# Attention loop: values split by rows of blocks, second scores weighed ahead of the division, one loop without prologue

## What was changed

`value` is split by rows of blocks and may be issued in up to four pieces. In even heads PE issues them among `spread`, `turn_qk` and `mask`; in odd heads the rows 3 and 2 come behind the part x of the next head's scores, and the turn of their sums moves into the next head. On PE `turn_y` serves the head before last where it served the last one, and `project` stands behind the part y of the scores. On DVE the second scores (part y) of the next head are weighed ahead of the division, rope is split in two around the weighing of z, and the sums of squares move behind `largest`. ACT takes its work in another order, POOL no longer waits for `topped` before it normalises, and each engine has one loop body with guards in place of a prologue and an epilogue.

```diff
...
 OUT_GROUP = 2
+VALUE_PART = {0: "x", 1: "y", 3: "y", 2: "z"}
 SCORE_PARTS = {"x": (0, S, (0,)), "y": (S, S, (1, 3)), "z": (2 * S, 2 * P, (2,))}
...
-    def group_at(h):
-        first = h - 1 - OUT_GROUP
-        return first if first >= 0 and first % OUT_GROUP == 0 else None
+    def there(h):
+        return 0 <= h < heads
+    def group(h):
+        return there(h) and h % OUT_GROUP == 0
...
+                def add_qk(h):
                     c["rope_ab"].wait(dve, h + 1)
...
-                rope(0)
-                weigh(0, "x")
-                for h in range(heads):
-                    weigh(h, "y")
-                    weigh(h, "z")
-                    if group_at(h) is not None:
-                        add_group(group_at(h))
-                    if h >= 1:
+                for h in range(-1, heads + 2):
+                    if there(h + 1):
+                        rope(h + 1)
+                    if there(h):
+                        weigh(h, "z")
+                    if there(h + 1):
+                        add_qk(h + 1)
+                    if group(h - 3):
+                        add_group(h - 3)
+                    if there(h):
+                        largest(h)
+                    if there(h - 1):
                         sum_squares(h - 1)
-                    if h + 1 < heads:
-                        rope(h + 1)
-                    largest(h)
-                    read_top(h)
-                    if h + 1 < heads:
+                    if there(h):
+                        read_top(h)
+                    if there(h + 1):
                         weigh(h + 1, "x")
-                    divide(h)
-                sum_squares(heads - 1)
-                add_group(heads - OUT_GROUP)
+                        weigh(h + 1, "y")
+                    if there(h):
+                        divide(h)
...
                     c["rstd_ready"].wait(pool, h + 1)
-                    c["topped"].wait(pool, min(h + 2, heads))
                     both = y[h % 2][:, :, :, :].rearrange("p t u d -> p (t u) d")
...
-                keep_v(0)
-                decay_off(0)
-                decay_diagonal(0)
-                keep_qk(0)
-                for h in range(heads):
-                    square(h, "x")
-                    if h >= 1:
+                for h in range(-1, heads + 2):
+                    if there(h):
+                        square(h, "x")
+                        square(h, "y")
+                    if there(h - 2):
+                        keep_y(h - 2)
+                    if there(h - 1):
                         square_y(h - 1)
-                    square(h, "y")
-                    square(h, "z")
-                    if h + 1 < heads:
+                    if there(h + 1):
+                        keep_v(h + 1)
+                    if there(h):
+                        square(h, "z")
+                    if there(h + 1):
                         decay_off(h + 1)
-                        keep_v(h + 1)
-                    keep_o(h)
-                    if h + 1 < heads:
+                        keep_qk(h + 1)
                         decay_diagonal(h + 1)
-                        keep_qk(h + 1)
-                    if h >= 1:
-                        keep_y(h - 1)
-                square_y(heads - 1)
-                keep_y(heads - 1)
+                    if there(h):
+                        keep_o(h)
...
-                def value(h):
-                    c["v_ready"].wait(pe, h + 1)
-                    c["y_raw"].wait(pe, h)
-                    c["added"].wait(pe, groups_before(h))
-                    for i, part in ((0, "x"), (1, "y"), (3, "y"), (2, "z")):
+                def value(h, parts):
+                    if 0 in parts:
+                        c["v_ready"].wait(pe, h + 1)
+                        c["y_raw"].wait(pe, h)
+                        c["added"].wait(pe, groups_before(h))
+                    for i in parts:
+                        part = VALUE_PART[i]
                         c[f"squared_{part}"].wait(pe, h + 1)
...
                                              skip_group_check=True)
-                    c["valued"].by(last)
+                    if 2 in parts:
+                        c["valued"].by(last)
...
                     c["y_copied"].wait(pe, first + OUT_GROUP)
-                    c["y_raw"].wait(pe, h)
+                    c["y_raw"].wait(pe, min(h, heads))
                     for k in range(OUT_GROUP):
...
-                project(0)
-                spread(0)
-                mask(0)
-                turn_qk(0)
-                score(0, "x")
-                for h in range(heads):
-                    score(h, "y")
-                    score(h, "z")
-                    if group_at(h) is not None:
-                        output_group(group_at(h), h)
-                    if h + 1 < heads:
-                        project(h + 1)
-                        spread(h + 1)
-                    value(h)
-                    if h + 1 < heads:
-                        mask(h + 1)
-                    turn_o(h)
-                    if h + 1 < heads:
-                        turn_qk(h + 1)
-                    turn_top(h)
-                    if h + 1 < heads:
-                        score(h + 1, "x")
-                    if h >= 1:
-                        turn_y(h - 1)
-                turn_y(heads - 1)
-                output_group(heads - OUT_GROUP, heads)
+                for h in range(-1, heads + 2):
+                    if there(h):
+                        score(h, "y")
+                    if h % 2 == 0:
+                        if there(h - 1):
+                            turn_o(h - 1)
+                        if there(h + 1):
+                            project(h + 1)
+                        if there(h):
+                            score(h, "z")
+                        if there(h - 2):
+                            turn_y(h - 2)
+                        if there(h):
+                            value(h, (0, 1))
+                        if there(h + 1):
+                            spread(h + 1)
+                        if there(h):
+                            value(h, (3,))
+                        if there(h + 1):
+                            turn_qk(h + 1)
+                        if there(h):
+                            value(h, (2,))
+                        if there(h + 1):
+                            mask(h + 1)
+                        if there(h):
+                            turn_top(h)
+                        if there(h + 1):
+                            score(h + 1, "x")
+                        if there(h):
+                            turn_o(h)
+                    else:
+                        if there(h + 1):
+                            project(h + 1)
+                        if there(h - 2):
+                            turn_y(h - 2)
+                        if there(h):
+                            score(h, "z")
+                        if group(h - 3):
+                            output_group(h - 3, h)
+                        if there(h + 1):
+                            spread(h + 1)
+                            turn_qk(h + 1)
+                        if there(h):
+                            value(h, (0,))
+                        if there(h + 1):
+                            mask(h + 1)
+                        if there(h):
+                            value(h, (1,))
+                            turn_top(h)
+                        if there(h + 1):
+                            score(h + 1, "x")
+                        if there(h):
+                            value(h, (3, 2))
 def program(nc, dram, out, stages):
```

## The program it belongs to

```python
q, k = _rope(q), _rope(k)                       # k and v shared by 2 query heads
s = einsum('bthd,bshd->bhts', q, k) * scale
logits = 2 * log(abs(s) + 1e-30) + log_G[:, :, :, None] - log_G[:, :, None, :]
logits = where(tril, logits, -inf)
a = exp(logits - max(logits))                   # that is s*s * decay, over its largest
y = einsum('bhts,bshd->bthd', a, v) / (a.sum(-1) + 1e-06)
y = (y - mean(y)) / sqrt(var(y) + 1e-09) * ln_w
out = y.reshape(B, T, hq * d) @ w_proj
```

## The kernel as it stood

| | before |
|---|---|
| median of 3 runs | 1901.0 us (1896.96 to 1901.1) |
| profiled execution, its own time | 1899.54 us |
| span of its profile | 1897.8 us |
| PE busy over the span | 1453.4 us (77%) |
| DVE busy | 1270.5 us (67%) |
| ACT busy | 1059.4 us (56%) |
| POOL busy | 681.2 us (36%) |

### Its profile

How to read it: one execution, slowest core, us unless ns; L and a number is a source line. 1 busy time by engine, 2 the same in 40 slices (tenths; PEclk the granted TensorE clock), 3 DMA queues, 4 the chain that set the end, 5 groups by cost and what they waited for, 6 DMA issues and landing times. The chain is left out here.

```text
span 1897.8 us, 30011 instructions
## 1 busy us (share of the span) xinstructions
PE 1453.4 (77%) x9624; PEld 1086.2 (57%) x9624; DVE 1270.5 (67%) x2666; ACT 1059.4 (56%) x2657; POOL 681.2 (36%) x688
## 2 busy tenths in 40 slices
PE   3699638965997136946999999999999999985790
PEld 3599613444997126934555555555555555555790
DVE  5665357656653665543888888888888888884551
ACT  5366425443665343643666666666666676664460
POOL 0386377002873744361122222222222222220526
PEclk8699858976999557956999999999999999995795
DMA  6122411010222223210000000000000000001223
GB/s 205 34 70 72 148 38 37 1 48 21 70 73 51 69 57 101 64 49 3 1 1 1 1 1 1 1 1 1 1 1 1 1 1 1 1 1 45 56 57 90
DMA packets 75497, 70.02 MB, mean 37 GB/s; under 512 B 12320, under 2 KB 67632, under 8 KB 75088
## 3 DMA queue, kind: packets, MB, share of 16 engines
q1 hardware_dynamic: 62032, 40.82, 7.0%
q0 software_dynamic: 13312, 27.29, 6.3%
HBM read 42.89 MB, written 25.17 MB: 36 GB/s over the span
## 5 line engine op out<-in xcount | busy, mean ns | idle before, releaser
L626 POOL DMA_INDIRECT m_xg<-xn_rows,m_row_of x224 | 253.0, 1129 | 378.3 <-POOLq L461 274.5
L670 ACT ACTIVATE m_hid<-m_h_ps,m_wb 128x128 f32<-128x128 f32 x896 | 255.7, 369 | 133.7 <-PE m_h_ps L696 133.2
L644 DVE COPY m_wb<-l_experts 128x1156 f32 x224 | 188.1, 842 | 166.3 <-DVE m_ys L656 154.6
L696 PE MATMUL m_h_ps<-m_xg_t,m_wb 128*128 128x128 f32 x1792 | 243.8, 280 | 1.8 <-ACT m_xg_t L664 1.0
L704 PE MATMUL m_y_ps<-m_wb,m_hid 128*128 128x128 f32 x1792 | 238.4, 276 | 1.4 <-ACT m_hid L670 1.4
L696 PEld LDWEIGHTS m_h_ps<-m_xg_t,m_wb 128*128 128x128 f32 x1792 | 224.2, 197 | 3.8 <-issue 2.6
L704 PEld LDWEIGHTS m_y_ps<-m_wb,m_hid 128*128 128x128 f32 x1792 | 219.5, 193 | 2.1 <-ACT m_hid L670 2.1
L1478 DVE SCALAR_TENSOR_TENSOR pa_a<-pa_s_ps,pa_decay 128x1024 f32<-128x1024 f32 (+1 forms) x192 | 193.9, 1037 | 8.2 <-PE pa_s_ps L1696 8.2
L1574 ACT ACTIVATE pa_a<-pa_a 128x1024 f32<-128x1024 f32 (+1 forms) x192 | 168.6, 909 | 45.3 <-DVE pa_a L1478 38.0
L1696 PE MATMUL pa_s_ps<-pa_q_t,pa_k_t 64*128 64x512 f32 (+3 forms) x1024 | 178.9, 466 | 1.9 <-ACT pa_k_t L1607 1.3
L1552 POOL TENSOR_TENSOR pa_y_rstd<-pa_sq_sum,pa_head_eps 128x8 f32<-128x8 f32 x64 | 13.5, 211 | 446.8 <-DVE pa_sq_sum L1518 446.8
(11 more groups left out here) (272 smaller groups left out, 2800.5 us busy)
## 6 DMA issues: line engine op xcount, KB each, us to landing
y_slots<-m_ys SPq DMA_DIRECT2D x224, 64.0 KB, 1.5
l_experts<-in_l_experts_dram SPq DMA_DIRECT2D x2, 4624.0 KB, 15.3
xn_rows<-m_nm_xn SPq DMA_DIRECT2D x24, 256.0 KB, 2.3
m_xg<-xn_rows,m_row_of POOLq DMA_INDIRECT x224
stream<-in_x_dram SPq DMA_DIRECT2D x8, 256.0 KB, 5.4
m_yl<-y_slots,m_slot_of POOLq DMA_INDIRECT x128, 2.5
xn_rows<-m_cm_xn SPq DMA_DIRECT2D x8, 256.0 KB, 2.2
out_dram<-stream SPq DMA_DIRECT2D x8, 256.0 KB, 2.4
```

The costliest lines, as they stand in the source:

```text
L626: pool.indirect_dma_start(xg[j % R][:, :], None, net.xn_rows, bass.IndirectOffsetOnAxis(ap=row_of[:, j:j + 1], axis=0)).then_inc(gathered[ ...
L644: c["w_ready"].by(dve.tensor_copy(wb[j % W_RING][:, :], flat(experts.weights[:, bass.ds(e, 1), :])))
L670: last = act.activation(hid[j % 2][:, k, :], h_ps[j % 2][:, k, :], ACT.Gelu, bias=wb[j % W_RING][:, B1_AT + k:B1_AT + k + 1])
L696: last = pe.matmul(h_ps[j % 2][:, k, :], wb[j % W_RING][:, k * P:(k + 1) * P], xg_t[j % 2][:, :], start=True, stop=True, skip_group_check= ...
```

## Measured

Change in run time: -0.88%.

| | before | after |
|---|---|---|
| median | 1900.39 us (4 runs, 1896.96 to 1901.1) | 1882.86 us (4 runs, 1881.51 to 1884.13) |
| ratio to before | | 0.9912, 95% interval 0.9899 to 0.9924 |
| profiled execution, its own time | 1899.54 us | 1883.32 us |
| span of its profile | 1897.8 us | 1881.6 us |
| PE busy over the span | 1453.4 us | 1484.5 us |

The kernel became 0.88% faster, 17.5 us by the medians.

A forecast was written before the change was run, and what follows sets the result against it. Neither PE nor DVE was the limit alone; with PE's waits filled, DVE would set the pace. Up to 2.1 us gained less 1.2 given back took 0.9 off a pair; 32 pairs gave 29 us: 1872 us, range 1850 to 1893.

The forecast's parts named there:

- The stand of DVE: Attention loop, DVE idle while PE turns the largest scores: the 0.67 us sum of squares moves in, about 1.2 us off a pair.
- DVE would set the pace once PE's waits were filled: Attention loop: split values give PE work in its waits, worth at most 2.0 us a pair; DVE then sets the pace.
- PE has no new work: Attention loop, PE: the change adds no work to PE, whose clock is already full; no cost was counted.
- The odd head's waits for the output projection and the queries: DVE in odd heads: the wait behind the output projection, 0.9 us, goes.
- The wait of the first weighing for the late values: Odd heads: the next head's first weighing waits until the last values are through, an estimated 0.6 us given back.
- that of the second weighing for its scores: Even heads: the second weighing waits about 0.4 us for its scores, given back from the gain.
- The 0.2 us that it allowed for new waits: Pair of heads: an allowance of about 0.2 us for new waits, taken off the gain.
- the start of the loop: Start of the attention loop: removing the prologue moves under 1 us.
- The rival of slower DVE instructions: POOL's normalisation, freed from its wait, slows overlapped DVE instructions; with longer waits, 0.5 us a head lost, about 1905 us.

## Looking back

### Why the prediction was right, and where its terms missed

The forecast was 1872 us in a range of 1850 to 1893, from a pair of heads that would fall from 25.2 to 24.3 us. The direction and the range held: 1882.86 us, with a pair of 24.52 us. The gain was mis-sized, 17.5 us where 29 were forecast; the wide range held it. That the pair came within 0.2 us of the forecast is luck in part, as errors of both signs add up in it (below).

**The main cause.** The sum of squares (0.67 us) left the chain weighing, largest scores, turn of the largest scores, and went into the stretch in which DVE stands while PE turns them. That it carries the gain was tested: with the sum of squares alone put back ahead of the largest scores the pair took 25.17 us and the kernel 1903.63 us, no faster than before. It does not carry it alone. In the kernel before, the same move, together with a later turn of the normalised rows, cost time (1915.74 us, 25.81 us a pair): DVE reached the rotary tables 0.6 us sooner, the projection of queries and keys on PE came 0.4 to 0.65 us later, and DVE waited for it 0.7 to 1.0 us in every head. And with all values in one piece the changed kernel took 1912.82 us and 25.54 us a pair. The gain is that of a shorter chain on DVE together with an order of PE that keeps up with it, with the queries turned among the values. The rest of the change was not taken apart: no run undid the place of the projection, ACT's new order or GpSimd's dropped wait alone.

**The stand of DVE: 1.2 us a pair forecast, 0.7 measured.** This is the term that was too large. The forecast took the sum of squares to hide fully in both heads. In even heads it did (the wait fell from 1.19 to 0.60 us). In odd heads of the changed kernel the largest scores end at 1317.55, but PE, in the values of row 1, turns them only from 1318.11, and DVE waits 1.09 us. Putting the instruction back therefore costs 0.57 us in even heads and 0.09 in odd ones. So the forecast's step that DVE would set the pace once PE's waits were filled held in even heads alone; in odd heads PE sets it. The trace before had a hint of this: there PE waited for the largest scores 0.69 us in an even head, but only 0.28 in an odd one (up to 1301.78), which is all that DVE's chain could lose there before PE was the late one, in PE's old order.

**"PE has no new work": wrong in its pace.** The forecast counted the same PE work for the cut values. From the first matmul of a piece to the next other matmul, the values take 2.30 us in one piece; cut up, they take 1.66 + 0.43 + 0.59 = 2.68 us in an even head and 1.01 + 0.80 + 0.80 = 2.61 in an odd one. The values of an even head and what follows each piece, before and after:

```profile
1308.21 2.37 PE L1709 MATMUL pa_o_ps<-pa_a,pa_v 128*64 128x512 f32 x16
1310.51 0.39 PE L1678 MATMUL pa_g_ps<-pa_mask_b,pa_ident_b 128*128 128x512 bf16 x1
```

```profile
1301.07 1.72 PE L1715 MATMUL pa_o_ps<-pa_a,pa_v 128*64 128x512 f32 x8
1302.73 0.39 PE L1677 MATMUL pa_g_ps<-pa_gate_all,pa_select_b 96*128 96x512 bf16 x1
1303.05 0.44 PE L1715 MATMUL pa_o_ps<-pa_a,pa_v 128*64 128x128 f32 x4
1303.48 0.63 PE L1666 MATMUL pa_p_ps<-ident,pa_qk 128*128 128x128 f32 x4
...
1304.47 0.65 PE L1715 MATMUL pa_o_ps<-pa_a,pa_v 128*64 128x256 f32 x4
1305.06 0.39 PE L1682 MATMUL pa_g_ps<-pa_mask_b,pa_ident_b 128*128 128x512 bf16 x1
```

That is 0.7 us a pair for the same matmuls. The Trainium skill, TensorEngine Tiling (Array Packing), Key Properties, says that changing the tiling mode drains TensorE. The trace agrees so far as each added piece of the values, which go in tiles of 128x64 among other matmuls, costs 0.15 to 0.19 us; no run took the change of mode away alone, so that it is this and not the waits between the pieces stays argued. PE is now busy 98.2 of 100 us, nearly a limit of its own.

**The other terms of the pair.** The odd head's waits for the output projection and the queries, 0.9 us, went as forecast. The wait of the first weighing for the late values was 0.81 us where 0.6 were forecast, that of the second weighing for its scores 0.39 where 0.4 were. Neither could be had back: with rows 3 and 2 of the odd heads' values ahead of the turn of the largest scores the kernel took 1890.80 us, with the second weighing behind the division 1889.23 us, both slower than the change.

**The sum of the pair.** DVE's waits gave 0.7 + 0.9 - 0.8 - 0.4 = 0.4 us, where the forecast had 1.2 + 0.9 - 0.6 - 0.4 = 1.1. The 0.2 us that it allowed for new waits did not come, and 0.26 us came from DVE's work between its waits, for which it had no term. About 0.2 of these go with the rotary step on DVE (rope), now split in two: before, the instruction that writes the turned queries and keys (at 1310.39) began 0.03 us after the end of the one whose result it reads (1309.41 + 0.95); with the weighing of z between them (at 1313.29), each begins 0.08 us before the end of the one ahead (1312.42 + 0.95), which saves 0.11 us a head. No run tested this split alone. So the pair fell by 0.68 us where 0.9 were forecast.

**From the pair to the whole.** Between the divisions of the 64 heads lie 32 odd intervals (from an even head to the odd one, 13.47 us before and 13.02 after) and 31 even ones (11.73 and 11.50). They should save 32 x 0.45 + 31 x 0.23 = 21.5 us, and 17.5 were measured, by the medians and also from the first division to the last. Most of the difference, 3.3 us, is in the first odd head. These are the products of its division and of the one before it, in the kernel before:

```profile
915.99 0.69 DVE L1512 TENSOR_TENSOR pa_y<-pa_o_ps,pa_den 128x512 f32<-128x512 f32 x1
...
927.71 0.69 DVE L1512 TENSOR_TENSOR pa_y<-pa_o_ps,pa_den 128x512 f32<-128x512 f32 x1
```

and in the kernel after, with PE's wait and two windows that show its clock:

```profile
917.09 0.69 DVE L1518 TENSOR_TENSOR pa_y<-pa_o_ps,pa_den 128x512 f32<-128x512 f32 x1
...
921.12 0.63 PE L1666 MATMUL pa_p_ps<-ident,pa_qk 128*128 128x128 f32 x4 [2.77 <-DVE pa_qk L1474]
...
931.64 0.69 DVE L1518 TENSOR_TENSOR pa_y<-pa_o_ps,pa_den 128x512 f32<-128x512 f32 x1
```

```profile
919.00:922.00 3.00, 0.88 (x8) 0.83 (x8) 2.90 (x5) 2.24 (x6) 0.00 (x0) 1.00 0.00 0
922.00:926.00 4.00, 4.00 (x13) 0.89 (x12) 1.65 (x3) 2.64 (x7) 2.07 (x3) 0.57 0.00 0
```

The interval was 11.72 us and is 14.55, where the other odd ones became 0.45 shorter: 2.83 + 0.45 = 3.3 us. In this head there is no output projection and no normalised row to turn yet, and the values stand behind the turn of the queries; so PE stood 2.77 us, and then its clock was at 0.57 on average over 4 us, at its lower level for most of it. How much of the 3.3 us is the stand and how much the clock stays open: with the second weighing behind the division PE stood 2.52 us at this place, its clock stayed at 1.00, and the interval was 13.64 us. The first division also comes 1.1 us later than before (917.09 against 915.99); the spans of the two profiles differ by 16.2 us. The forecast gave less than 1 us to the start of the loop.

**The rival of slower DVE instructions** beside GpSimd, freed from its wait, did not come: the large weighing took 1215 ns before and 1220 after, the first step of the largest scores 950 and 955.

### What to carry to other kernels

Where two engines hand work back and forth, move what nobody waits for into the stretch in which its engine stands anyway, then look whether the other engine is ready at the end of the shorter chain; here the move without PE's new order lost time. How long the other engine waits at the hand-over before the change tells how much the chain can lose before that engine is the late one. Cutting a block of matmuls into pieces to fill waits costs pace at each cut (0.7 us a pair here, for six pieces instead of two), so cut where the order demands it and no more. Look at the first turns of a loop by themselves: work that fills a wait in the steady state may not exist there yet.

### What the runs showed of the hardware

TensorE's clock can fall after a short stretch of little work. In the changed kernel with the even heads' values in one piece behind the turn of the queries (1968.70 us), PE had one matmul of 0.38 us between 1313.47 and 1315.80, came from the full clock, and was at 0.50 (1.2 GHz) from 1316 to 1318. It fell so in nearly every even head. The Trainium skill, TensorE: Matmul & The Clock Gate, Part 1, calls the lower clock the default from which activity releases the array, and lists 1.2 and 2.4 GHz as the idle and the busy state; the windows of 1 us agree, with 0.50 and 1.00 as the values between changes. The length of the stand alone does not tell: the same two waits in the first even head of this run (0.78 and 1.18 us, with the same matmul between them) left the clock at 1.00, and so did the wait of 2.52 us in the first odd head of the kernel with the second weighing behind the division, while one of 2.77 us at that place in the changed kernel was followed by the lower level.

GpSimd can be slowed without DVE being slowed. With the sum of squares ahead of the largest scores, its two small instructions run beside DVE's largest scores, which have two inputs in SBUF. These rows are of GpSimd in that kernel and then in the changed one:

```profile
L1562 POOL TENSOR_TENSOR pa_y_rstd<-pa_y_rstd,pa_minus_half 128x8 f32<-128x8 f32 x40 | 86.1, 2153 | 3.1
...
L1560 POOL TENSOR_TENSOR pa_y_rstd<-pa_sq_sum,pa_head_eps 128x8 f32<-128x8 f32 x40 | 33.8, 845 | 335.6 <-DVE pa_sq_sum L1524 335.6
```

```profile
L1562 POOL TENSOR_TENSOR pa_y_rstd<-pa_y_rstd,pa_minus_half 128x8 f32<-128x8 f32 x40 | 65.5, 1636 | 3.1
...
L1560 POOL TENSOR_TENSOR pa_y_rstd<-pa_sq_sum,pa_head_eps 128x8 f32<-128x8 f32 x40 | 8.0, 200 | 369.3 <-DVE pa_sq_sum L1524 369.3
```

The addition of 8 elements a partition took 845 ns instead of 200 and the power 2153 instead of 1636, while DVE's instruction kept its 0.95 us. In one head of that kernel the addition began at 1300.79, beside DVE's instruction of 1300.63, and ended at 1301.63, where DVE's ended at 1301.58. The Trainium skill, Advanced Engine Details and Errata, GPSIMD Details, says that GpSimd shares an interface for reading and one for writing with DVE and conflicts with DVE instructions that have two inputs in SBUF; the rows agree, and here it was GpSimd that paid.
